# Cross attention with experts on one core: heads copied out by two engines and scaled afterwards, q's low half moved to GpSimd

**Trace summary.** The page is one execution under the profiler, slowest core; times in us unless marked ns, Lnnn a source line. Parts: engine busy times, 40 slices in busy tenths (PEclk is TensorE's granted clock), DMA queues, the critical chain, the costliest instruction groups (busy, mean ns, idle before and its releaser), DMA issues. The chain is left out here.

```text
span 1597.3 us, 49206 instructions
## 1 busy us (share of the span) xinstructions
PE 1403.9 (88%) x16250; PEld 1185.2 (74%) x16251; DVE 1095.7 (69%) x2254; ACT 926.4 (58%) x1686; POOL 761.7 (48%) x878
## 2 busy tenths in 40 slices
PE   3888888888888788669799999999999999999996
PEld 1566666666666566559688898888888889888885
DVE  4788888888888888769555555555555555555553
ACT  2566666667676767427455555555555555555553
POOL 2444444444454545227545454544545445454454
PEclk9899999999999999859899999999999999999998
DMA  3344344443444434500383332323233232232322
GB/s 130 100 118 120 114 119 117 118 117 117 117 121 118 117 117 122 150 10 0 134 280 60 48 49 43 51 46 48 46 46 50 46 49 47 45 49 46 49 46 40
DMA packets 94581, 134.16 MB, mean 84 GB/s; under 512 B 11056, under 2 KB 72656, under 8 KB 93456
## 3 DMA queue, kind: packets, MB, share of 16 engines
q1 hardware_dynamic: 67024, 94.86, 19.9%
q0 software_dynamic: 27456, 37.77, 14.7%
HBM read 73.61 MB, written 52.69 MB: 79 GB/s over the span
## 5 line engine op out<-in xcount | busy, mean ns | idle before, releaser
L1299 PE MATMUL pe_h<-xe_T,we_sb 128*128 128x256 f16 x3408 | 420.2, 273 | 12.4 <-issue 10.1
L1313 PE MATMUL pe_y<-we_sb,h_hl 128*128 x3408 | 418.2, 273 | 1.4 <-DVE h_hl L1367 1.4
L1364 DVE TENSOR_TENSOR sq_sb<-r_sb 128x512 f32<-128x512 f32 x284 | 195.9, 690 | 317.9 <-ACT r_sb L1259 310.2
L1299 PEld LDWEIGHTS pe_h<-xe_T,we_sb 128*128 x3408 | 332.5, 98 | 57.2 <-issue 18.0
L1313 PEld LDWEIGHTS pe_y<-we_sb,h_hl 128*128 128x128 f16 x3408 | 332.7, 98 | 40.2 <-issue 1.7
L1207 POOL DMA_INDIRECT rows_in<-xn_rows,idx_st x146 | 147.9, 1013 | 369.7 <-PE pe_x L1280 315.2
L1217 POOL DMA_INDIRECT out_rows<-y_sb,idx_st x142 | 246.2, 1734 | 46.8 <-issue 43.1
L1259 ACT ACTIVATE r_sb<-pe_h 128x512 f32<-128x512 f32 x284 | 167.6, 590 | 162.4 <-PE pe_h L1299 161.3
L1367 DVE TENSOR_TENSOR h_hl<-sq_sb,h_hl 128x512 f16<-128x512 f32 x284 | 196.6, 692 | 23.0 <-ACT h_hl L1263 3.6
L1263 ACT ACTIVATE h_hl<-r_sb 128x512 f16<-128x512 f32 x284 | 179.0, 630 | 21.2 <-ACT r_sb L1259 3.4
L1249 ACT ACTIVATE y_sb<-pe_y,p_st 128x256 f32<-128x256 f32 x142 | 67.2, 473 | 176.3 <-PE pe_y L1313 165.8
(11 more groups left out here) (151 smaller groups left out, 2250.5 us busy)
## 6 DMA issues: line engine op xcount, KB each, us to landing
wp_raw<-in_w SPq DMA_DIRECT2D x64, 256.0 KB, 4.2
w_split<-wp_s SPq DMA_DIRECT2D x64, 256.0 KB, 3.1
we_sb<-w_split SPq DMA_DIRECT2D x8, 2048.0 KB, 8.3
xg<-in_x SPq DMA_DIRECT2D x18, 512.0 KB, 5.9
cg<-in_ctxT SPq DMA_DIRECT2D x18, 512.0 KB, 6.7
out_rows<-x SPq DMA_DIRECT2D x64, 128.0 KB, 2.5
xn_rows<-xn SPq DMA_DIRECT2D x64, 128.0 KB, 1.7
vw<-vw SPq DMA_DIRECT2D x32, 192.0 KB, 2.7
```

What stands on the lines that cost most here:

```text
L1299: i = pe.matmul(ps_h[:, c % 2, half * MT:(half + 1) * MT], weights(v, w, ci * F + f * P, P), xT[:, b, a, ci], start=(ci == 0 and w == 0 an ...
L1313: i = pe.matmul(ps_y[:, b, s, 0:D], h_hl[:, c % HR, a, half * MT + s * P:half * MT + (s + 1) * P], weights(v, w, at, D), start=(c == 0 and ...
L1364: dve.tensor_tensor(sq_sb[:, c % 2], r_sb[:, c % 2], r_sb[:, c % 2], ALU.mult).then_inc(sq_done, 1)
```

**Old kernel.**

| | us |
|---|---|
| median of 3 runs | 1598.71 (1598.16 to 1599.7) |
| profiled execution | 1599.14, its span 1597.3 |
| PE busy in the span | 1403.9 (88%) |
| DVE (VectorE) busy | 1095.7 (69%) |
| ACT (ScalarE) busy | 926.4 (58%) |
| POOL (GpSimd) busy | 761.7 (48%) |

**Task.**

```python
# attention, seen as 2 rows of 1024 positions in the original, here 64 sequences of 128
xn = layernorm(x)
Q = split_heads(xn @ Wq.T + bq); K = split_heads(ctx @ Wk.T + bk); V = split_heads(ctx @ Wv.T + bv)
scores = einsum('bhsd,bhswd->bhsw', Q, K_windows) / sqrt(16)      # masked, causal
out = einsum('bhsw,bhswd->bhsd', softmax(scores), V_windows)
x = x + tanh(g_xattn) * (merge_heads(out) @ Wo.T + bo)
# experts
xf = layernorm(x)
logits = xf @ w_g.T
top_logits, top_idx = top_k(logits, 2)                            # capacity max(4, 1.25*N*2/8)
h = square(relu(buf @ c_fc)); expert_out = h @ c_proj
x = x + tanh(g_ffn) * sum(gathered * probs)
```

**Patch.**

`take_o` no longer multiplies. VectorE copies two of the four pieces of the heads out of PSUM, ScalarE the other two, and TensorE's next transposes wait for both. VectorE then multiplies the whole tile in SBUF by 1/sum in one instruction (`scale_o`), placed after the residual, and only the transposes of the heads wait for that. The low half of q is made by GpSimd from a float32 copy that ScalarE writes to `full`, as was done for x and v. The router's logits are copied out by ScalarE at the end of its step, and that copy waits for the residual of the previous sequence.

```diff
--- before.py
+++ after.py
@@ -182,9 +182,10 @@
         v_ps, v_hi, v_lo = sem("v_ps"), sem("v_hi"), sem("v_lo")
         v_shift = [sem(f"v_shift{i}") for i in range(2)]
         s_ps, mx_done, s_sub, e_done = sem("s_ps"), sem("mx_done"), sem("s_sub"), sem("e_done")
-        sum_done = sem("sum_done")
+        sum_done, pe_turn = sem("sum_done"), sem("pe_turn")
         pT_ps, pT_hi, pT_lo, rinv_done = sem("pT_ps"), sem("pT_hi"), sem("pT_lo"), sem("rinv_done")
-        o_ps, o_done, oT_ps, oT_done = sem("o_ps"), sem("o_done"), sem("oT_ps"), sem("oT_done")
+        o_low, o_high, o_done = sem("o_low"), sem("o_high"), sem("o_done")
+        o_ps, oT_ps, oT_done = sem("o_ps"), sem("oT_ps"), sem("oT_done")
         y_ps, x1_done, st2_done, xn2_done = sem("y_ps"), sem("x1_done"), sem("st2_done"), sem("xn2_done")
         x2T_ps, x2T_done, lg_ps, lg_done = sem("x2T_ps"), sem("x2T_done"), sem("lg_ps"), sem("lg_done")
         x1_out = [sem(f"x1_out{i}") for i in range(2)]
@@ -347,9 +348,11 @@
             def low_part(k, r, part):
 
                 g = (r // 4) % 2
-                pool.wait_ge(full_done, gcnt(k, r, 2) - (1 if part == 0 else 0))
+                pool.wait_ge(full_done, gcnt(k, r, 3) - 2 + (0, 1, None, 2)[part])
                 if part == 0:
                     pool.tensor_tensor(xT_hl[:, 1], full[:, :, :], xT_hl[:, 0], ALU.subtract).then_inc(xT_lo, 1)
+                if part == 1:
+                    pool.tensor_tensor(q_hl[:, 1], full[:, :, :], q_hl[:, 0], ALU.subtract).then_inc(q_lo, 1)
                 if part == 3:
                     pool.tensor_tensor(vw[:, g, 1, 1], full[:, :, :].rearrange("p a (b d) -> p (a b) d", d=D), vw[:, g, 1, 0],
                                        ALU.subtract).then_inc(v_lo, 1)
@@ -378,6 +381,7 @@
             low_part(0, 0, 0)
             rstd_in(0, 4)
             split_c(0, 0)
+            low_part(0, 0, 1)
             low_part(0, 0, 3)
             pool.wait_ge(init_act, 2)
             pool.tensor_scalar(gx_s[:, :], gtanh[:, 0:1], 1.0 / WA, None, ALU.mult)
@@ -406,7 +410,7 @@
                         if not isint(k) or r >= 4:
                             pool.wait_ge(x1_done, cnt(k, r - 3))
                         add_xb(k, r + 4)
-                if r % 4 in (0, 3) and has_next(k, r):
+                if r % 4 != 2 and has_next(k, r):
                     low_part(k, r + 4, r % 4)
                 if r % 4 == 1 and ahead(k, r):
                     rstd_in(k, r + 7)
@@ -428,10 +432,15 @@
             def keep_full(k, r, part):
 
                 if part > 0:
-                    act.wait_ge(xT_lo, gcnt(k, r))
+                    act.wait_ge(xT_lo if part == 1 else q_lo, gcnt(k, r))
                 elif not isint(k) or r >= 4:
                     act.wait_ge(v_lo, gcnt(k, r - 4))
-                act.activation(full[:, :, :], ps_g[:, :, :], ACT.Copy).then_inc(full_done, 1)
+                if part != 1:
+                    i = act.activation(full[:, :, :], ps_g[:, :, :], ACT.Copy)
+                else:
+                    for c in range(DC):
+                        i = act.activation(full[:, c], ps_g[:, c], ACT.Identity, bias=bq_s[:, c:c + 1])
+                i.then_inc(full_done, 1)
 
             def prep(k, r, part):
                 g = (r // 4) % 2
@@ -448,6 +457,7 @@
                     for c in range(DC):
                         i = act.activation(q_hl[:, 0, c], ps_g[:, c], ACT.Identity, bias=bq_s[:, c:c + 1])
                     i.then_inc(q_hi, 1)
+                    keep_full(k, r, 1)
                 if part == 2:
                     act.wait_ge(k_ps, gcnt(k, r))
                     act.activation(kT[:, g, 0, :, :, KPAD:KS], ps_g[:, :, :].rearrange("p c (b s) -> p c b s", b=GB), ACT.Copy).then_inc(k_hi, 1)
@@ -478,6 +488,23 @@
                     act.wait_ge(xn2_out[b], 16 * (4 * k + r // 2))
                     act.wait_ge(x2T_ps, cnt(k, r - 2))
                 act.activation(xn2[:, b], x1[:, b], ACT.Identity, bias=shift2[:, 0:1], scale=rstd2[:, 0:1]).then_inc(xn2_done, 1)
+
+            def keep_logits(k, r):
+                act.wait_ge(lg_ps, cnt(k, r))
+                if valid(k, r, -2):
+                    act.wait_ge(x1_done, cnt(k, r + 2))
+                act.activation(logits[:, bass.ds(8 * k + r, 1)].rearrange("p a e -> p (a e)"), ps_m[:, D:D + E], ACT.Copy).then_inc(lg_done, 1)
+
+            def take_o(k, r):
+
+                act.wait_ge(o_ps, cnt(k, r))
+                if not isint(k) or r >= 1:
+                    act.wait_ge(oT_ps, cnt(k, r - 1))
+                o = ps_p[:, :, :].rearrange("p a (n d) -> p (a n) d", d=64)
+                for v in range(V4 - 2, V4):
+                    rows = slice(32 * v, 32 * v + 32)
+                    i = act.activation(osb[rows], o[rows, :, v * HD:(v + 1) * HD], ACT.Copy)
+                i.then_inc(o_high, 1)
 
             def high_piece(k, r):
 
@@ -523,10 +550,15 @@
                     weights(k, r + 1)
                 if has_next(k, r):
                     prep(k, r + 4, r % 4)
+                if valid(k, r, 0):
+                    take_o(k, r)
+                if has_next(k, r):
                     if r % 4 == 3 and ahead(k, r):
                         norm_out(k, r + 5)
                 if valid(k, r, 0):
                     high_piece(k, r)
+                if valid(k, r, 3):
+                    keep_logits(k, r - 3)
 
             weights(0, 0)
             schedule(act, step)
@@ -620,7 +652,8 @@
             def turn_p(k, r):
                 pe.wait_ge(e_done, cnt(k, r))
                 if not isint(k) or r >= 1:
-                    pe.wait_ge(o_done, cnt(k, r - 1))
+                    pe.wait_ge(o_low, cnt(k, r - 1))
+                    pe.wait_ge(o_high, cnt(k, r - 1))
                 for n in range(8):
                     i = pe.transpose(ps_p[:, n // 4, (n % 4) * P:(n % 4 + 1) * P],
                                      es[:, r % 2, 2 * n:2 * n + 2].rearrange("p a s -> p (a s)"), ident)
@@ -689,12 +722,13 @@
 
 
                 if valid(k, r, 1):
-                    pe.wait_ge(o_done, cnt(k, r - 1))
                     if valid(k, r, 2):
                         pe.wait_ge(oT_done, cnt(k, r - 2))
                 if valid(k, r, 0):
                     turn_p(k, r)
                 if valid(k, r, 1):
+                    pe.wait_ge(o_done, cnt(k, r - 1))
+                    pe.sem_inc(pe_turn, 1)
                     turn_o(k, r - 1)
                 if valid(k, r, 3):
                     pe.wait_ge(xn2_done, cnt(k, r - 3))
@@ -741,14 +775,6 @@
                     i = dve.bn_aggr(mv[:, b], stat[:, b])
                 i.then_inc(dve_ln, 1)
 
-            def low_q(k, r):
-
-                dve.wait_ge(q_hi, gcnt(k, r))
-                for c in range(DC):
-                    i = dve.scalar_tensor_tensor(out=q_hl[:, 1, c], in0=ps_g[:, c], scalar=bq_s[:, c:c + 1], in1=q_hl[:, 0, c],
-                                                 op0=ALU.add, op1=ALU.subtract)
-                i.then_inc(q_lo, 1)
-
             def heads_of_q(k, r, heads):
 
                 g = (r // 4) % 2
@@ -806,7 +832,6 @@
             dve.wait_ge(dve_ln, 3)
             dve.wait_ge(shift_done, 1)
             aggregate_in(0, 4)
-            low_q(0, 0)
             heads_of_q(0, 0, range(V4))
             low_k(0, 0)
             dve.wait_ge(bias_ps, 1)
@@ -845,16 +870,22 @@
 
             def take_o(k, r):
 
-                dve.wait_ge(rinv_done, cnt(k, r))
                 dve.wait_ge(o_ps, cnt(k, r))
                 if not isint(k) or r >= 1:
                     dve.wait_ge(oT_ps, cnt(k, r - 1))
                 o = ps_p[:, :, :].rearrange("p a (n d) -> p (a n) d", d=64)
-                for v in range(V4):
+                for v in range(V4 - 2):
                     rows = slice(32 * v, 32 * v + 32)
-                    i = dve.tensor_tensor(osb[rows], o[rows, :, v * HD:(v + 1) * HD],
-                                          rinv[rows].rearrange("p j x h -> p (j x h)").unsqueeze(2).to_broadcast([32, 16, HD]), ALU.mult)
-                i.then_inc(o_done, 1)
+                    i = dve.tensor_copy(osb[rows], o[rows, :, v * HD:(v + 1) * HD])
+                i.then_inc(o_low, 1)
+
+            def scale_o(k, r):
+
+                dve.wait_ge(rinv_done, cnt(k, r))
+                dve.wait_ge(o_low, cnt(k, r))
+                dve.wait_ge(o_high, cnt(k, r))
+                dve.tensor_tensor(osb[:, :, :], osb[:, :, :], rinv[:, :, :, :].rearrange("p j x h -> p (j x h)").unsqueeze(2).to_broadcast([P, 16, HD]),
+                                  ALU.mult).then_inc(o_done, 1)
 
             def residual(k, r):
                 b, g = r % 2, (r // 4) % 2
@@ -878,10 +909,6 @@
 
             def aggregate2(k, r):
                 dve.bn_aggr(mv2[:, :], stat2[:, :]).then_inc(st2_done, 1)
-
-            def keep_logits(k, r):
-                dve.wait_ge(lg_ps, cnt(k, r))
```

(7 more changed lines are left out.)

**Outcome.** Run time went up by 8.1%.

The changed kernel took 1727.38 us (median; 1724.84 to 1729.79), the kernel before, run beside it, 1598.43 us. The ratio is 1.0806, 95% interval 1.0787 to 1.0824: 129 us slower, 2.0 us for each of 64 sequences. The forecast was 1606 us and at most 1620.

What follows compares the result with a forecast made beforehand. VectorE was taken as the attention stage's fullest engine, binding only k's sequence. Per group, -0.6 - 0.1 + 0.95 + 0.45 = +0.7 us, times about 15, is 10 us less loose ends: 1606 us, range 1588 to 1620.

Steps and rivals of the forecast that it cites:

- One scale of the whole tile, about 0.4 us: Attention stage, VectorE: the new scaling of the heads adds about 0.4 us a sequence to its work.
- what leaves VectorE: Two of four head evictions, q's low half, the logits copy; with the scale added, some 0.95 us less a sequence.
- The step of a group in which x is split: ScalarE's two evictions and next probability copies queue behind its copy to "full": 0.76 plus 0.2 us, 0.95 us longer.
- that in which k is made: The only sequence bound by VectorE, with k's low half and masked copies of q: 0.6 us back.
- The one that made q's low half gains perhaps 0.1: The sequence with q's low half: perhaps 0.1 us shorter, since ScalarE has 1.35 us more to do.
- ScalarE's 1.35 us more: Extra ScalarE work in the sequence that made q's low half, limiting its gain; biased q copies 0.67 us each.
- GpSimd's pass of 2.1 us: GpSimd gains one pass of about 2.1 us a group; no term for it in the sum.
- VectorE's copies of 413 ns and ScalarE's of 375 ns: Head evictions: two of four leave VectorE, 0.84 us of 1.68 a sequence; ScalarE's two take some 0.37 us.
- VectorE's saving would not come through: Attention stage: not all VectorE saves is on the path; only the sequence with k's low half is VectorE-bound.
- ScalarE's eviction would stand behind its copy to "full": Where x is split, ScalarE's two evictions come behind that copy, its next probability copies behind them: 0.95 us longer.
- the 7 us forecast: Whole kernel slower: +0.7 us a group times about 15, 10 us less loose ends, to 1606 us; slower given 0.57.
- v 1.5 longer (0.45): The sequence of v: loses about 0.45 us, since at each second one TensorE's loop restart hides it.

**Why the prediction was wrong.**

The main cause of the 129 us is the new scaling instruction: with it left out the kernel took 1632.2 us instead of 1727.4, and with a read of the same tile and of 0.43 us in its place 1642.4 us. It cost 85 us by standing still while GpSimd ran, and by what that did to TensorE and to VectorE's later work. The kernel before took 1598.4 us.

**"One scale of the whole tile, about 0.4 us": the step that failed.** The forecast took this as the price of the scaling and set it against what leaves VectorE. It took 1.29 us in the mean of 100 to 600 us (407 ns least, 1568 ns median). Whether GpSimd would be reading SBUF at that moment was not asked. It is, in three of four steps: GpSimd's 2.13 us pass and the scaling are released by neighbouring copies of ScalarE, so in all but one of the 45 meetings the scaling began 0.84 us into the pass (0.90 in the other). The Trainium skill, "SBUF — State Buffer", section "SBUF: two separate sides", says that VectorE and GpSimd share one port pair as "an exclusive lock, not a bandwidth split", for a VectorE operation with two SBUF inputs against a GpSimd operation that reads SBUF. The trace agrees: 1.57 us where they meet, 0.41 us where they don't, and the replacement with one SBUF input never above 0.43 us. The evictions before multiplied too, with one input in PSUM, and took 419 ns in the mean; of the four at 329.86, 1.71 us together, the first ones ran beside this GpSimd pass of the kernel before, which lasted until 331.02:

```profile
328.89 2.13 POOL L339 TENSOR_TENSOR c_hl<-cg,c_hl 128x1024 f16<-128x1024 f32 x1 [1.83 <-ACT c_hl L426]
```

None of the 256 took more than 431 ns. Moving the multiplication behind the eviction made it the kind that collides.

**The scaling was summed as VectorE's work, not as TensorE's wait.** The sum counted 0.4 us on VectorE and saw only that it is less than what leaves. But the heads' transposes wait for it, and behind them in TensorE's program come the router's transposes, the scores, a quarter of the next group's projections and the heads. Before, they waited for the eviction alone, which the weights' transposes needed anyhow. The step of a group in which x is split was forecast 0.95 us longer and became 2.5 us longer (7.8 to 10.4); that in which k is made was forecast 0.6 us shorter and became 2.2 us longer (11.1 to 13.3). In the step of k the scaling itself took only 0.41 us, but it stands in VectorE's program behind k's low half and the masked copies of q, and TensorE waited 2.25 us for it (until 368.92).

**TensorE's clock was left out of the sum.** The granted clock fell from 0.97 to 0.84 in the attention stage (120 to 560 us), in stretches at the lower of its two levels (1.2 instead of 2.4 GHz) that began behind waits such as 2.05 us ahead of the weights' transposes and 0.64 us ahead of the heads'. It was 0.50 from 345.3 to 347.2, and twelve matmuls of 128x512 then took 4.81 us instead of 2.75. With eight matmuls a sequence added where TensorE waits, the clock was 0.96 and the time 1677.9 us: at least 49 of the 129 us are the clock's. It amplifies the waits and is no separate origin: with the scaling replaced by the read of 0.43 us it was 0.93. The Trainium skill, "TensorE: Matmul & The Clock Gate", section "What's actually happening", has the chip set this clock by how busy TensorE has been recently; the traces agree in the direction, 0.84 without the added matmuls and 0.96 with them.

**"The one that made q's low half gains perhaps 0.1": wrong sign.** With q's move alone the kernel took 1638.5 us, 38 more than before, and the step of q was 1.2 us longer. ScalarE's 1.35 us more was priced; GpSimd's pass of 2.1 us was named and given neither a price nor a reason for having none. GpSimd is busy only 48% of the time, but its program is in order, and the small chain that makes the second norm's factors, for which ScalarE waits ahead of exp, came out behind the pass. ScalarE stood 3.83 us there (1.95 before), and TensorE 3.25 us one step on (1.54 before).

**What held.** VectorE's copies of 413 ns and ScalarE's of 375 ns; that VectorE's saving would not come through; and that ScalarE's eviction would stand behind its copy to "full" (in the step of x it started at 341.63, right behind that copy). The direction came out too, but for the most part by luck: the 7 us forecast were for ScalarE's order, and the larger part of the 129 us is the scaling's. What the forecast's own terms were worth shows in the kernel with the read of 0.43 us, the length that the forecast gave the scaling: it was 42 us slower than the kernel before. By its trace, in the mean of twelve groups, the step of k was 1.3 us shorter (forecast 0.6 shorter), x 1.4 longer (0.95), v 1.5 longer (0.45), and q 0.9 longer (0.1 shorter). So the gain in the step of k was real, and the scaling hid it; and with the scaling as short as forecast the time would still have been above the range, q's move being the next largest cost.

**The logits' copy on ScalarE** was expected by me, after the first runs, to cost most of what q and the logits cost together (47 us). It did not: q alone costs 38. The logits' own share was not measured alone; the difference of 9 us is hardly clear of the noise of the two comparisons.

**What to carry over.**

Price a moved instruction by where its operands lie and by who runs at that moment, not by its elements alone: here the multiplication that rode on a PSUM eviction took 0.42 us beside GpSimd, and the one from SBUF to SBUF 1.57 us. For every engine with a fixed program, write down what stands behind a new wait; GpSimd was less than half busy and still late. And a new wait of about two microseconds on TensorE can cost more than itself: ask what it would be if the matmuls that follow it ran at half clock.

**What the runs showed of the hardware.**

- An f32 128x256 multiplication with both inputs in SBUF took 0.41 us with no large GpSimd pass beside it and 1.57 us when it began 0.84 us into a GpSimd pass of 2.13 us, ending 0.28 us behind it; 45 of 64 were of the slow kind. Batch statistics of the same 128x256, one SBUF input, took 0.41 to 0.43 us beside the same passes, and the evictions of 32x256 with one input in PSUM and one in SBUF 0.40 to 0.43 us.
- It works the other way too: in the kernel with only q's low half moved, GpSimd's 128x1 power took 1.17 us instead of 0.54 while VectorE made masked float16 copies of 128x2048. These copies took up to 1.23 us each in the kernel before and 2.51 us after (120 to 560 us), against 0.74 us at best.
- TensorE's clock fell to half behind waits of 2.05 us (with 0.64 us shortly after) and 3.25 us: 1.95 us instead of 1.29 for 48 score matmuls, 4.87 instead of 2.79 us for v's projection. Useless matmuls in the waits made the changed kernel 49 us faster.
